# A decoder layer on eight cores: the first chunk's stages by feature halves, its input copies ahead of weight sums, and other filler matmuls

**Profile.** The page is one execution under the profiler, slowest core; times in us unless marked ns, Lnnn a source line. Parts: engine busy times, 40 slices in busy tenths (PEclk is TensorE's granted clock), DMA queues, the critical chain, the costliest instruction groups (busy, mean ns, idle before and its releaser), DMA issues.

```text
span 166.9 us, 5729 instructions; the slowest of 8 cores (164.5 to 166.9 us)
## 1 busy us (share of the span) xinstructions
PE 152.2 (91%) x2250; PEld 120.0 (72%) x2250; DVE 126.1 (76%) x530; ACT 83.1 (50%) x301; POOL 57.2 (34%) x143
## 2 busy tenths in 40 slices
PE   0469956999999999999999999999999999999983
PEld 0358636688788979877999898768985676656641
DVE  5679674799888589999986989896765457774593
ACT  3556094566477676766434754233361433133641
POOL 4452290421454649853072763230204100000300
PEclk9999999999999999999999999999999999999999
DMA  3989981000000000000000000000000010000000
GB/s 47 266 268 344 338 289 60 0 6 0 4 0 6 0 4 0 6 4 0 4 2 4 0 4 4 31 4 2 4 0 4 2 35 4 0 6 0 31 0 31
DMA packets 3338, 7.57 MB, mean 45 GB/s; under 512 B 496, under 2 KB 1648, under 8 KB 2928
## 3 DMA queue, kind: packets, MB, share of 16 engines
q1 hardware_dynamic: 3312, 7.22, 14.2%
HBM read 6.69 MB, written 0.52 MB: 43 GB/s over the span
## 4 chain that ended last, share of the span: by engine, by line
PE 77%; DMA 8%; ACT 4%; SPq 4%; DVE 4%; issue 2%; ACTq 0%
PE ps_rec L1212 23%; PE ps_rec L1233 16%; PE ps_rec L1238 10%; PE ps_a L1291 9%; DMA w_in<-in_gate 8%; PE ps_rec L1348 4%; PE ps_x L1251 4%; PE ps_gu L1398 3%; SPq L422 3%; PE ps_f L1257 2%; PE ps_x L1257 2%; PE ps_x L1438 1%; ACT w_abs L719 1%; DVE amh L1113 1%; PE ps_gu L1407 1%
## 5 line engine op out<-in xcount | busy, mean ns | idle before, releaser
L1212 PE MATMUL ps_rec<-warm 128*128 128x376 f16 (+2 forms) x238 | 65.4, 348 | 0.0
L615 ACT ACTIVATE ps_ring<-ps_rec 128x8 f32<-128x8 f32 x127 | 20.6, 162 | 59.1 <-PE ps_rec L1238 57.0
L1233 PEld LDWEIGHTS ps_rec<-gs_hi,a_hi 128*128 128x128 f16 x508 | 31.7, 96 | 17.4 <-DVE gs_hi L829 13.9
L1233 PE MATMUL ps_rec<-gs_hi,a_hi 128*128 128x4 f16 x508 | 42.8, 169 | 0.1
L1233 PE MATMUL ps_rec<-gs_hi,a_lo 128*128 128x4 f16 x508 | 41.4, 167 | 0.0
L829 DVE SCALAR_TENSOR_TENSOR gs_hi<-tau,ps_ring 128x8 f16<-128x8 f32 x127 | 21.2, 167 | 19.1 <-ACT ps_ring L615 17.1
L1233 PEld LDWEIGHTS ps_rec<-gs_hi,a_lo 128*128 128x128 f16 x508 | 32.8, 97 | 0.0
L1238 PE MATMUL ps_rec<-gs_lo,a_hi 128*128 128x4 f16 x508 | 32.7, 169 | 0.0
L833 DVE TENSOR_TENSOR_SCAN gs_lo<-ps_ring,gs_hi 128x24 f16<-128x24 f32 x127 | 26.3, 207 | 4.3
L1212 PEld LDWEIGHTS ps_rec<-warm 128*128 128x128 f16 x238 | 20.4, 97 | 7.8 <-issue 0.4
L1238 PEld LDWEIGHTS ps_rec<-gs_lo,a_hi 128*128 128x128 f16 x508 | 21.3, 97 | 0.0
(11 more groups left out here) (216 smaller groups left out, 277.1 us busy)
## 6 DMA issues: line engine op xcount, KB each, us to landing
w_in<-in_gate SPq DMA_DIRECT2D x1, 1024.0 KB, 12.9
w_in<-in_up SPq DMA_DIRECT2D x1, 1024.0 KB, 16.0
w_in<-in_down SPq DMA_DIRECT2D x1, 1024.0 KB, 17.7
xin<-in_x SPq DMA_DIRECT2D x4, 128.0 KB, 11.2
cin<-in_ctx SPq DMA_DIRECT2D x1, 512.0 KB, 10.0
out<-ot SPq DMA_DIRECT2D x4, 128.0 KB, 1.7
wk<-in_wk SPq DMA_DIRECT2D x1, 256.0 KB, 5.2
wv<-in_wv SPq DMA_DIRECT2D x1, 256.0 KB, 5.4
```

Source lines behind the costliest of these rows:

```text
L615: act.activation(state, halves(ps_rec[s.p], s)[:, :, k * B:(k + 1) * B], ACT.Tanh, scale=1.0 / PRE_SCALE).then_inc(s_state, 1)
L1212: pe.matmul(spare[:, 0:w], warm[:, 0:P], warm[:, 0:w], start=not add, stop=True, skip_group_check=add)
L1233: pe.matmul(out(m), w[:, k2, m * P:(m + 1) * P], gs_hi[q][:, :, k2, 2], start=False, stop=False, skip_group_check=True)
```

**Starting point.**

| what | value |
| --- | --- |
| time, median of 3 runs | 167.58 us (166.57 to 169.53) |
| profiled execution, its own time | 168.69 us |
| its span on the slowest core (core 7) | 166.9 us |
| spans of the other seven cores | 164.5 to 165.0 us |
| TensorE busy, core 7 | 152.2 us, 91% |
| VectorE busy | 126.1 us, 76% |
| ScalarE busy | 83.1 us, 50% |
| GpSimd busy | 57.2 us, 34% |
| granted TensorE clock, mean of each core | 0.998 to 1.000 |

**Computes.**

```python
# 1: time mixing (D = 256)
xn = layernorm(x); xx = shift_by_one_step(xn)
k, v, r = [(xn * mix + xx * (1 - mix)) @ W.T for mix, W in ...]
x = x + (sigmoid(r) * wkv(w, u, k, v)) @ W_output.T

# 2: two recurrences over the 128 steps, q = layernorm(x), k = v = ctx
def step(carry, xs):
    r, state = carry
    qt, kt, vt = xs
    r = decay * r + kt * vt
    retained = (qt * r).reshape(B, D)
    inp = retained @ Wi.T + bi
    gate = sigmoid(inp @ Wg.T + bg)
    blended = gate * state + (1.0 - gate) * inp
    state = tanh(blended @ A.T + inp @ Bm.T)
    out = state @ Wo.T + bo
    return (r, state), out
x = x + outs

# 3: gated feed-forward, weights rounded to -1, 0, 1 by mean |w|, activations to 8 bits
scale = 1 / clip(mean(abs(w)), 1e-5)
wq = clip(round(w * scale), -1, 1) / scale
x = x + bitlinear(silu(bitlinear(layernorm(x), w_gate)) * bitlinear(layernorm(x), w_up), w_down)
```

**Change tried.** It alters the order of work of the first chunk and some fillers; what is computed stays.

- The first chunk's stages from the second transposes to the gated product work by feature halves (`retained_half`, `inp_from`, `evac_inp_half`, `gate_from`, `evac_gate_half`, `gated_half`, `first_preactivation`), each half with its own PSUM bank and its own semaphore count; later chunks keep their form with shifted counts (`by_half`).
- ScalarE: five of the gate weight's eight sums stand ahead of the input copies, a sixth between the input and the gate copies, and two go into the recurrence steps (`SUM_AT` grows by two places). The second chunk's k copy moves ahead of the sums, and `mix_weights_now` for v behind the gate copies.
- VectorE: part 0 of the recurrence weights moves ahead of the second norm's statistics, parts 1 and 2 stay between `retained` and the gated product, part 3 moves behind the gated product. The weight totals come one or two steps later.
- TensorE: four fillers of 512 columns when x has landed, two behind the first transposes; 8 in place of 6 behind the output projection; three after the second transposes and input matmuls are gone; 5 in place of 7 ahead of the last chunk's `xq_T`.

```diff
@@ -65,18 +65,18 @@
 FIRST, SECOND, LAST = CHUNKS[0], CHUNKS[1], CHUNKS[-1]
 SETS = sorted({s.set for s in CHUNKS})
 
-SUM_AT = [0, 1, 2, 7, 8, 9, 10, 11, 12, 13, 14]
+SUM_AT = [0, 1, 2, 7, 8, 9, 10, 11, 12, 13, 14, 15, 16]
 SUM_AT_VECTOR = [0, 2, 3, 7, 8]
 ROUND_AT = [17, 18, 19, 20, 21, 22, 23, 24, 26, 27, 29, 30, 31, 32, 33, 34, 39, 40, 42, 44, 45, 49, 52, 54]
 CLIP_AT = [19, 20, 21, 21, 23, 23, 24, 25, 27, 28, 30, 31, 32, 38, 39, 44, 47, 47, 55, 56, 57, 57, 58, 58]
-TERNARY_AT = [20, 21, 22, 23, 24, 25, 26, 27, 29, 30, 32, 33, 37, 39, 41, 45, 50, 51, 56, 57, 58, 59, 60, 61]
+TERNARY_AT = [20, 21, 22, 23, 24, 25, 26, 27, 29, 30, 32, 33, 37, 39, 40, 45, 50, 51, 56, 57, 58, 59, 60, 61]
 WARM_N = 512
 BUSY = 1400
 RING, GROUP = 16, 8
 GROUPS = T // GROUP
 
 
-FILL_AHEAD = [1, 2, 4, 2] + [1, 2, 1, 2] * 3
+FILL_AHEAD = [1, 2, 8, 2] + [1, 2, 1, 2] * 3
 KEEP_AFTER = [7, 8, 9, 7] + [7, 7, 9, 7] * 2 + [7, 7, 7, 7]
 
 
@@ -140,8 +140,8 @@
     return [(g, piece, *mj) for g, mj in zip(at, which)]
 
 
-SUM_START = pieces(0)
-SUM_SCALAR = pieces(1, part=slice(0, 4)) + pieces(2, part=slice(0, 7))
+SUM_START = pieces(0, part=slice(0, 6))
+SUM_SCALAR = pieces(0, part=slice(6, 8)) + pieces(1, part=slice(0, 4)) + pieces(2, part=slice(0, 7))
 SUM_VECTOR = pieces(1, part=slice(4, 8)) + pieces(2, part=slice(7, 8))
 
 
@@ -339,6 +339,22 @@
 
             return ps_rec[LAST.p] if s is LAST else ps_f
 
+        def by_half(s):
+
+            return s.c + H
+
+        def kept_bank(h):
+
+            return (ps_x, ps_f)[h][:, 0:FIRST.n]
+
+        def inp_bank(m):
+
+            return (ps_x, ps_gu[1])[m][:, 0:FIRST.n]
+
+        def gate_bank(m):
+
+            return (ps_f, ps_gu[0])[m][:, 0:FIRST.n]
+
         def quarter(t, q):
             return t[:, q * NK // QUARTERS:(q + 1) * NK // QUARTERS, 0:LAST.n]
 
@@ -399,7 +415,7 @@
             normalise(eng, s, 1, ps_x[0:s.n, 0:D] if s is FIRST else x2[s.p][0:s.n], xn2[s.p][0:s.n])
 
         def gated_inp(eng, s):
-            wait(eng, s_tau, s.c + 1)
+            wait(eng, s_tau, by_half(s))
             w = slice(0, s.n)
             eng.tensor_tensor(ginp[s.p][:, :, w], tau[s.p][:, :, w], inp[s.p][:, :, w], ALU.mult).then_inc(s_ginp, 1)
 
@@ -696,8 +712,20 @@
                     last = act.activation(ratio[s.set][:, h], dif[2][s.set][:, h], ACT.Exp, bias=nfirst[:, h:h + 1])
                 last.then_inc(s_exp, 1)
 
+            def evac_inp_half(h):
+
+                act.wait_ge(pe_inp, h + 1)
+                act.activation(inp[FIRST.p][:, h, 0:FIRST.n], inp_bank(h), ACT.Identity, bias=cols[:, 5, h:h + 1])\
+                    .then_inc(s_inp, 1)
+
+            def evac_gate_half(h):
+
+                act.wait_ge(pe_gate, h + 1)
+                act.activation(tau[FIRST.p][:, h, 0:FIRST.n], gate_bank(h), ACT.Tanh, bias=bgh[:, h:h + 1], scale=0.5)\
+                    .then_inc(s_tau, 1)
+
             def evac_inp(s):
-                wait(act, pe_inp, s.c + 1)
+                wait(act, pe_inp, by_half(s))
                 for h in range(H):
                     last = act.activation(inp[s.p][:, h, 0:s.n], halves(ps_x, s)[:, h], ACT.Identity,
                                           bias=cols[:, 5, h:h + 1])
@@ -705,7 +733,7 @@
 
             def evac_gate(s):
 
-                wait(act, pe_gate, s.c + 1)
+                wait(act, pe_gate, by_half(s))
                 for h in range(H):
                     last = act.activation(tau[s.p][:, h, 0:s.n], halves(ps_x, s)[:, h], ACT.Tanh,
                                           bias=bgh[:, h:h + 1], scale=0.5)
@@ -789,14 +817,15 @@
                 (evac_first, 0), (evac_first, 1), (scaled_first, 1, 0), (scaled_first, 1, 1), (scaled_first, 2, 0),
                 (scaled_first, 2, 1), (mix_weights_now, 0), (evac_k, FIRST), (norm1_second,),
                 (exp_key, FIRST), (exp_decay, FIRST), (exp_bonus, FIRST), (evac_v, FIRST), (evac_norm, SECOND),
-                (denominator, FIRST), (evac_r, FIRST), (one_more, FIRST), (square_ctx, FIRST),
-            ] + [(weight_sum, *mj) for mj in SUM_START] + [
-                (evac_k, SECOND), (mix_weights_now, 1), (evac_inp, FIRST), (square_ctx, SECOND), (evac_gate, FIRST),
+                (denominator, FIRST), (evac_r, FIRST), (one_more, FIRST), (square_ctx, FIRST), (evac_k, SECOND),
+            ] + [(weight_sum, *mj) for mj in SUM_START[:5]] + [
+                (evac_inp_half, 0), (evac_inp_half, 1), (weight_sum, *SUM_START[5]), (evac_gate_half, 0), (evac_gate_half, 1),
+                (square_ctx, SECOND), (mix_weights_now, 1),
             ], pre=[
                 (-47, evac_norm), (-48, square_ctx), (-33, evac_k), (-29, exp_decay), (-28, exp_key), (-27, exp_bonus), (-26, evac_v),
                 (-21, evac_r), (-7, evac_inp), (-4, evac_gate),
             ], post=[
-                (9, quantise_x), (11, evac_xq), (15, silu_tanh, 0), (18, silu_tanh, 1), (19, silu_tanh, 2),
+                (9, quantise_x), (11, evac_xq), (15, silu_tanh, 0), (17, silu_tanh, 1), (19, silu_tanh, 2),
                 (26, silu_tanh, 3),
                 (32, quantise_h, 0), (33, quantise_h, 1), (34, evac_hq, 0), (39, evac_hq, 1),
             ], late=[
@@ -842,7 +871,7 @@
                 k = (g - s.first) * B
                 if j == 0:
                     dve.wait_ge(s_ring, 1)
-                wait(dve, s_tau, s.c + 1)
+                wait(dve, s_tau, by_half(s))
                 dve.tensor_scalar(triples(g, GROUP)[:, :, :, 1].rearrange("p b h -> p h b"),
                                   tau[s.p][:, :, k:k + GROUP * B], 1.0, None, ALU.add).then_inc(s_ring, 1)
 
@@ -1035,8 +1064,23 @@
                 dve.wait_ge(pe_att, 1)
                 dve.tensor_tensor(x2bo[0:FIRST.n, FIRST.c], ps_x[0:FIRST.n, 0:D], bo[0:FIRST.n], ALU.add).then_inc(s_x2bo, 1)
 
+            def retained_half(h):
+
+                s = FIRST
+                dve.wait_ge(pe_xn2T, h + 1)
+                dve.wait_ge(s_retr, 1)
+                dve.tensor_tensor(tokens(ret[s.p], s)[:, h], kept_bank(h).rearrange("p (t b) -> p t b", b=B),
+                                  rseg[s.set][:, h, :, 1:s.seg].rearrange("p b t -> p t b"), ALU.mult).then_inc(s_ret, 1)
+
+            def gated_half(h):
+
+                dve.wait_ge(s_tau, h + 1)
+                w = slice(0, FIRST.n)
+                dve.tensor_tensor(ginp[FIRST.p][:, h, w], tau[FIRST.p][:, h, w], inp[FIRST.p][:, h, w], ALU.mult)\
+                    .then_inc(s_ginp, 1)
+
             def retained(s):
-                wait(dve, pe_xn2T, s.c + 1)
+                wait(dve, pe_xn2T, by_half(s))
                 wait(dve, s_retr, s.c + 1)
                 dve.tensor_tensor(tokens(ret[s.p], s),
                                   ps_x[:, 0:H * s.n].rearrange("p (h t b) -> p h t b", h=H, b=B),
@@ -1166,9 +1210,10 @@
                 (stats1, SECOND), (mixed_first, 2), (scan_max, FIRST), (difference, dve, FIRST, 1),
                 (decay_difference, FIRST), (difference, dve, FIRST, 2), (scan_q, FIRST), (bonus_q, FIRST),
                 (weighted, dve, FIRST), (scan_p, FIRST), (bonus_p, FIRST), (reciprocal, FIRST, 0),
-                (quotient, dve, FIRST), (retention, FIRST), 
-                (stats2, FIRST), (first_residual_bias,), (norm2, dve, FIRST), (retained, FIRST), (recurrence_weights, 0),
-                (recurrence_weights, 1), (recurrence_weights, 2), (recurrence_weights, 3), (gated_inp, dve, FIRST),
+                (quotient, dve, FIRST), (retention, FIRST), (recurrence_weights, 0), (stats2, FIRST),
+                (first_residual_bias,), (norm2, dve, FIRST), (retained_half, 0), (retained_half, 1),
+                (recurrence_weights, 1), (recurrence_weights, 2), (gated_half, 0), (gated_half, 1),
+                (recurrence_weights, 3),
                 (fill, 0),
             ], pre=[
                 (-50, stats1), (-48, on_dve(norm1)), (-31, scan_max), (-28, retention), (-27, scan_q),
@@ -1186,8 +1231,8 @@
                 (20, hidden_max, 1), (21, gate_silu, 2), (23, hidden, 2), (24, gate_silu, 3), (25, hidden, 3),
                 (25, hidden_max, 2), (26, hidden_max, 3), (27, hidden_scales), (27, hidden_clamped), (28, quantise_h, 1),
             ], once=[
-                (8, weight_totals, 0, 2), (15, weight_scales, 0, 2),
-                (16, weight_totals, 2, 3), (19, weight_scales, 2, 3)]
+                (10, weight_totals, 0, 2), (15, weight_scales, 0, 2),
+                (17, weight_totals, 2, 3), (19, weight_scales, 2, 3)]
                 + [(fill_step(j), fill, j) for j in range(RING_READY, GROUPS)]
                 + [(keep_step(j), keep_group, j) for j in range(GROUPS)]
                 + [(s.end, keep, s.end, s.end) for s in CHUNKS[:-1]]
@@ -1213,6 +1258,11 @@
                               skip_group_check=add)
 
             pe.wait_ge(s_ident16, 1)
+
+            def first_filler():
+
+                pe.wait_ge(ld_x[0], 16)
+                keep_warm(4 * WARM_N)
 
             def step(s, g):
 
@@ -1299,7 +1349,7 @@
```

(74 more changed lines are left out.)

**Forecast.** The kernel was taken as a serial sequence: first chunk's stages, 127 TensorE-full steps, last feed-forward. Gains 1.8 + 0.2 - 0.2 + 0.4 = 2.2 us, perhaps 0.1 lost, gave 165.2 us from 167.58, range 163.8 to 166.6.

**Effect.** The kernel now needs 0.98% less time.

The changed kernel takes 165.66 us (median of 4 runs, 164.91 to 165.78) against 167.48 for the kernel before in 4 runs beside it (167.19 in the 25 runs of the later comparison). The ratio is 0.9902, 95% interval 0.9873 to 0.993: faster by 1.0%, some 1.6 us. Some executions of any of these kernels run at a visibly lower granted clock and take longer; the ratios leave them out, the medians do not. Of the eight cores the spans are 162.7 to 163.1 us, where seven were at 164.5 to 165.0 and core 7 at 166.9. Core 7 of the profile before, with its late weights, was an exception: in 24 later executions of that kernel the slowest core lay 0.1 to 0.8 us over the median core, and in one more on another chip 1.05 us.

What follows compares the result with a forecast made beforehand.

Steps and rivals of the forecast that it cites:

- only the stretches ahead of the first step and behind the last one count: Whole kernel: nothing shortens the 127 steps near 0.96 us, so only time before step 1 and behind step 127 counts.
- two weight sums moved into steps 15 and 16: Recurrence steps 15 and 16: the two weight sums moved there may cost 0.1 us.
- the halves are worth 1.8 us: First chunk before step 1: halves overlap each stage with the next, about 1.8 us gained on most cores.
- half of the last 1.16 us of matmuls: First chunk's last preactivation matmuls (1.16 us): half of them move ahead of the second gated half.
- ScalarE's new order helps only a core with late weights: Before step 1: ScalarE's sums cost seven cores little; on core 7, five sums instead of eight save about 0.7 us more.
- nearly 3: Total gain in us forecast for a core with late weights, such as core 7 (gate weights at 21.02 us).
- the early fillers are worth 0.2 us: First projection: early fillers may bring the faster matmul rate and k up to 1 us sooner; counted 0.2 us on most cores.
- even a quicker k would be caught by VectorE: First stage: VectorE is busy with x_mix until 9.02 us, and ScalarE's exponential waits behind the second norm.
- moving part of the recurrence weights ahead of the statistics costs 0.2 us: VectorE before the second norm: part 0 of the recurrence weights (0.87 us) delays the statistics by 0.2 us.
- two of seven fillers at the end are worth 0.4 us: Tail: seven fillers outlast xqm, ready at 155.82; five would end at 156.07 instead of 156.50, gaining 0.4 us.

**Why the time fell by 1.6 us, and what of the prediction held.**

**The main cause.** Most of the gain is the overlap of the feature halves in the first chunk's stages. From the second norm to the first tanh of the recurrence the kernel took 7.27 us before and 5.89 after. With the stages whole again and everything else of the change kept it took 7.25, and the whole kernel took 166.77 us beside 167.19 for the kernel before, with a ratio of 0.9993, where the changed kernel takes 165.66 with a ratio of 0.9902. Second comes the tail: 0.43 us for two fillers that stood ahead of a transposition whose input was ready; put back, they cost that stretch exactly as much. The rest of the change nets near nothing in the traces.

**That only the stretches ahead of the first step and behind the last one count: right.** The steps stay near 0.96 us; from first tanh to last state output the time even grew, by 0.15 us. The forecast had named 0.1 for two weight sums moved into steps 15 and 16. With ScalarE's old order it was 122.84 us instead of 122.99, so that order does cost it. Half of this is one interval, between the eleventh and the twelfth tanh: it takes 0.96 us in the median with the old order and 0.08 us more with the two sums moved in. Steps 15 and 16 themselves show no stretch on core 1, and which instruction is to blame was not settled.

**That the halves are worth 1.8 us: right in mechanism, too large by 0.4.** The forecast counted 0.3 to 0.5 us at each of four places and half of the last 1.16 us of matmuls, which comes to 1.8 only with the lowest value at all four. Link by link (medians, differences of start times), halving saved 0.11 us between norm and retained, 0.46 between retained and input copy, 0.48 between input and gate copy, 0.26 between gate copy and gated product, and 0.07 from gated product to tanh. The first four make 1.31 us, near the 1.2 they were counted at. The step that missed is the last term, that half of the 1.16 us of gated preactivation matmuls would move ahead of the second half product: 0.58 us forecast, 0.07 measured.

Two things are saved at a link. The matmuls start behind the first half of the elementwise operation (`ret` whole 0.61 us, its half 0.38 before they can start). And where the next stage takes halves too, it starts on the first output half, which is complete after six of the eight matmuls: 0.92 us in place of 1.14. Together that is some 0.45 us at retained, and the input link adds up in the same way. The last link has only the first of the two savings, because the tanh waits for all eight gated matmuls, and a small one, because the gated product is short: 0.43 us whole, 0.55 for its two halves together, 0.35 up to the first matmul. That TensorE's load was the main reason, since sixteen matmuls run unbroken for 1.79 us, was a tempting reading and is wrong: with the eight matmuls on the ungated input left out, TensorE stood idle for 0.56 us ahead of the gated ones and the stretch lost only another 0.07 us.

The Trainium skill, page "VectorE: DVE Perf Modes", section on the TRN2 errata, states a fixed cost of each VectorE instruction, with (N + 151) / 0.96 ns for an fp32 tensor_tensor add; as an estimate from that page 424 ns for 256 elements and 291 for 128, if a multiplication costs what an add does. The trace agrees: 0.43 us for the whole product and 0.29 us for each half, where half of 0.43 would be 0.21.

**That ScalarE's new order helps only a core with late weights: not refuted, and not shown either.** With the old order put back (eight sums, a copy and a scaling ahead of the input copies) the copies began 4.3 us after the gate weights of the feed-forward landed; in the traced execution that cost 0.5 us on one core, less or nothing on the others, 0.07 in the median, and the recurrence gave 0.16 back. The median core's span stayed at 162.8 us. But in five of ten executions of that kernel the slowest core was 1.65 us or more behind the median one, at a mean granted clock of 0.979 to 0.990, against none of 24 for the kernel before and none of 10 for the changed kernel and its variants with the new order and halves; no trace shows why. The core of the kernel before with its gate weights at 21.02 us, on which the forecast's "nearly 3" rested, was an exception: in 25 later executions of that kernel the slowest core was never more than 1.05 us over the median one.

**That the early fillers are worth 0.2 us: too high.** With them alone the first statistics to the y product took 0.15 us less, which is within what single cores differ by, and the kernel took 167.27 us beside 167.19. The profile gives a granted clock of 1.00 throughout, yet 512-column fillers start 0.43 us apart at first and 0.216 later, which is the ratio of TensorE's two levels, 1.2 and 2.4 GHz. The four fillers behind x's arrival bring the faster level only behind the k matmuls, which still take 2.05 us on most cores. The forecast reasoned that even a quicker k would be caught by VectorE; eight fillers from 1.18 us on, in the changed kernel, showed it: k fell to 1.13 us on seven cores, the stretch up to the y product by 0.25 us, and the kernel took 165.56 us, no measurable gain.

The Trainium skill, page "TensorE: Matmul & The Clock Gate", Part 1, states that the default state is throttled and that activity releases the throttle, and gives 426.7 and 215.7 ns from start to start for 512 columns in the two states. The fillers' spacing here agrees with both.

**That moving part of the recurrence weights ahead of the statistics costs 0.2 us: right in sign.** It cost 0.07 us: from output projection to statistics 1.14 us in the two kernels without the move that were traced, 1.21 in all six with it. The operation took 0.66 us there and not the 0.87 of its old place.

**That two of seven fillers at the end are worth 0.4 us: right.** It was 0.43 us, and the transposition's input was ready as forecast.

**The sum.** Forecast were 2.2 us, from -1.8, -0.2, +0.2 and -0.4, with 0.1 us allowed for the two moved sums. From 167.58 that is 165.4, or 165.5 with the 0.1; the forecast's 165.2 is a little lower, perhaps for a core with late weights, which did not recur. Measured by stretches were -1.38, -0.12, +0.07, -0.43 and +0.15, in all -1.71, and -1.6 in the time. So the range held with a gain forecast that was 0.6 us too high, most of it the one term above: the range was 2.8 us wide, and the forecast time of 165.2 tests the size of the gain only weakly.

**What to carry to other kernels.**

When a serial chain of matmul and elementwise stages is cut into halves, count two things for each link: what of the elementwise operation no longer stands ahead of the first matmul (0.23 us of 0.61 here, a little less than half), and, only where the next stage takes halves too, the matmuls behind the first complete output half (two of eight, 0.22 us). Half of the matmuls is never saved, and where the next stage needs all outputs only the first saving is left. Ask of every filler whether what stands behind it was ready earlier: two fillers too many in an exposed place cost 0.43 us, six useful-looking ones ahead of a stage that another engine sets brought nothing. And look at several cores, and at several executions, before pricing a wait on a transfer: it may be that of one execution, and one trace does not show how often a core falls behind.

**What had not been expected of the hardware.**

The profile's granted clock was 1.00 in a stretch (3 to 7 us) in which fillers and fp32 matmuls took twice their later time (eight k matmuls 2.05 us, later 1.06). The durations tell the level there, the granted clock does not. The moment of the change also differed by core: with the same six fillers the v matmuls took 1.06 us on one core and 1.91 on another of the same execution, and with eight fillers from 1.18 us on the k matmuls took 1.13 us on seven cores and 2.05 on the eighth.
